# Layer 1's convolution taps from GpSimd, the step bias in softplus, and two products moved between engines

## The diff under test

- The 5 rows of taps and bias (`taps1`) are loaded on all 128 partitions, already tiled so in memory, instead of on one partition with four rows spread by TensorE (`spread_taps`). The load moves behind that of `pb2`.
- GpSimd multiplies the taps by the projection's weights, one half of the channels at a time; before, VectorE did it, two taps at a time. GpSimd also halves layer 1's context (before: ScalarE) and makes `D*u` of layer 0 (before: ScalarE).
- `dt_proj_b` is the bias operand of ScalarE's softplus, in two halves; the matmuls that put it into PSUM (`dt_bias`) are gone, for both layers. Layer 0's two halves lie in two banks.
- Both halves of layer 1's input projection stand together behind the first spreads; before, one stood ahead of the product `D*u` and one behind the second spread.
- Layer 1's tanh, `u` (k = 1 to k = 4 on VectorE), projections and the layer norm's application stand some states later in layer 0's loop.
- The warm-up matmuls ahead are 4, 9, 1 instead of 4, 10, 3.

```diff
-WARM_FIRST = [4, 10, 3]
+WARM_FIRST = [4, 9, 1]
...
+            pool.wait_ge(sm("u_ready0"), NH)
+            pool.tensor_tensor(prod[:, 2], us[0], chan[:, 0, :, cb_D:cb_D + 1].broadcast_to([P, NH, L]), ALU.mult).then_inc(sm("Du_ready"), 1)
             inverse_root(1)
+            pool.wait_ge(sm("ld_b2"), 16)
+            pool.tensor_tensor(ctxw[1], ctxw[1], halves[:, 0:1].broadcast_to([P, LP]), ALU.mult).then_inc(sm("ctx1_halved"), 1)
+            pool.wait_ge(sm("ld_taps1"), 16)
+            for h in range(NH):
+                z = slice(h * P, (h + 1) * P)
+                pool.tensor_tensor(taps1[:, 0:DC, z], taps1[:, 0:DC, z], inw[1][:, z].unsqueeze(1).broadcast_to([P, DC, P]), ALU.mult
+                                   ).then_inc(sm("taps1_ready"), 1)
...
-                act_e.wait_ge(sm(f"pre_done{ly}"), 1)
-                A(delta[ly], z_of(ly), ACT.Softplus).then_inc(sm(f"delta_ready{ly}"), 1)
+                for h in range(NH):
+                    act_e.wait_ge(sm(f"pre_done{ly}"), h + 1 if ly == 0 else NH)
+                    A(delta[ly][:, h], PS[:, dt_bank[ly][h], h * L:(h + 1) * L], ACT.Softplus, bias=chan[:, ly, h, cb_dt:cb_dt + 1]).then_inc(sm(f"delta_ready{ly}"), 1)
...
-            act_e.wait_ge(sm("ld_b2"), 16)
-            A(ctxw[1], ctxw[1], ACT.Copy, scale=0.5).then_inc(sm("ctx1_halved"), 1)
-
-            for h in range(NH):
-                act_e.wait_ge(sm("u_ready0"), h + 1)
-                ins = A(prod[:, 2, h], us[0][:, h], ACT.Copy, scale=chan[:, 0, h, cb_D:cb_D + 1])
-            ins.then_inc(sm("Du_ready"), 1)
             take_proj(0)
...
-                if k == 0:
+                if k == 2:
                     conv_tanh(1)
-                if k == 2:
+                if k == 4:
                     act_e.wait_ge(sm("nmr_ready"), 1)
...
-                if k == 4:
+                if k == 7:
                     take_proj(1)
...
             warm_up(WARM_FIRST[1])
-            spread_taps()
             pe.wait_ge(sm("ld_b1"), 16)
             x_proj(0)
-            pe.wait_ge(sm("ld_b2"), 16)
-            dt_bias(0)
             warm_up(WARM_FIRST[2])
             pe.wait_ge(sm("ld_dt"), 16)
             dt_proj(0)
@@
             spread_B0(0)
             spread_C0(0)
-            pe.wait_ge(sm("ctx1_halved"), 1)
-            pe.wait_ge(sm("taps1_ready"), 2)
-            in_proj1(0)
+            pe.wait_ge(sm("ld_b2"), 16)
             pe.wait_ge(sm("Du_ready"), 1)
...
+            pe.wait_ge(sm("delta_ready0"), NH)
+            spread_C0(1)
             spread_B0(1)
-            pe.wait_ge(sm("delta_ready0"), 1)
-            spread_C0(1)
-            in_proj1(1)
+            pe.wait_ge(sm("ctx1_halved"), 1)
+            for h in range(NH):
+                pe.wait_ge(sm("taps1_ready"), h + 1)
+                in_proj1(h)
...
-            make_taps(0)
             v.wait_ge(sm("ld_b1"), 16)
             norm_stats(xs, NT)
             split_bc(0)
-            make_taps(1)
...
-                if k == 1:
+                if k == 4:
                     make_u(1)
```

More of the change, by code:

```diff
@@ L116, in flamingo_gated_block @@
         rnd = sb("rnd", [P, 1])
-        halves = sb("halves", [1, L])
+        halves = sb("halves", [P, L])
         htap = sb("htap", [P, NH, DC + 1])
@@ L166, in flamingo_gated_block @@
         combB = work[:, 3].rearrange("p (i t) -> p i t", i=2)
-        taprow = sb("taprow", [1, DC + 1, DI])[:].rearrange("p c d -> p (c d)")
-        taps1 = sb("taps1", [P, DC, DI])
+        taps1 = sb("taps1", [P, DC + 1, DI])
         stage = [sb(f"stage{i}", [P, FW])[:] for i in range(2)]
@@ L198, in pickrow @@
             return onehot[:, n:n + 1].broadcast_to([3 * BC, P])
-        def z_of(ly):
-            return PS[:, dt_bank[ly], :].rearrange("p (h t) -> p h t", h=NH)
         S = {}
@@ L223, in raw_of @@
             return raw[:, s % NRAW]
-        in_bank, xp_bank, dt_bank, sum_bank = ((0, 1), (5, 7)), (2, 7), (3, 5), (7, COMB, COMB)
+        in_bank, xp_bank, dt_bank, sum_bank = ((0, 1), (5, 7)), (2, 7), ((3, 5), (5, 5)), (7, COMB, COMB)
         block = ctx.enter_context(nc.Block())
@@ L235, in _ @@
                 sp.dma_start(onehot[i * BC:(i + 1) * BC], a["identb"][0:BC, 0:BC]).then_inc(sm("ld_sel"), 16)
-            sp.dma_start(taprow.rearrange("p (c d) -> p c d", c=DC + 1), a["taps1"][0:1]).then_inc(sm("ld_taps1"), 16)
             sp.dma_start(pb2[:], a["pb2"][:, 0:PB2A]).then_inc(sm("ld_b2"), 16)
+            sp.dma_start(taps1[:], a["taps1"]).then_inc(sm("ld_taps1"), 16)
             sp.dma_start(hadw[:], a["pb2"][:, PB2A:]).then_inc(sm("ld_had"), 16)
@@ L295, in yacc @@
                 pool.tensor_tensor(y1[:], y1[:], prod1, ALU.add).then_inc(sm("yacc1"), 1)
+            pool.wait_ge(sm("ld_a"), 16)
+            pool.wait_ge(sm("u_ready0"), NH)
+            pool.tensor_tensor(prod[:, 2], us[0], chan[:, 0, :, cb_D:cb_D + 1].broadcast_to([P, NH, L]), ALU.mult).then_inc(sm("Du_ready"), 1)
             inverse_root(1)
+            pool.wait_ge(sm("ld_b2"), 16)
[5 more added lines that the diff above has]
+                                   ).then_inc(sm("taps1_ready"), 1)
             pool.wait_ge(sm("du_ready0"), 1)
@@ L434, in _ @@
             tables("exp_and_others")
-            act_e.wait_ge(sm("delta_ready0"), 1)
+            act_e.wait_ge(sm("delta_ready0"), NH)
             exp_dA(0, 0)
@@ L450, in _ @@
                     ins.then_inc(sm("z_ready"), 1)
-                if k == 3:
+                if k == 5:
                     act_e.wait_ge(sm("z_ready"), 1)
@@ L505, in _ @@
             A(probs[:], left[:], ACT.Exp).then_inc(sm("pexp_ready"), 1)
-            act_e.wait_ge(sm("delta_ready1"), 1)
+            act_e.wait_ge(sm("delta_ready1"), NH)
             tanh_gate(0)
@@ L582, in in_proj0 @@
                               ).then_inc(sm("in_done0"), 1)
[L584 to L589, removed]
             def in_proj1(h):
@@ L595, in in_proj1 @@
                     pe.matmul(PS[:, in_bank[1][h], 0:L], taps1[:, c, z], ctxw[1][:, c:c + L], start=(c == 0), stop=False)
-                pe.matmul(PS[:, in_bank[1][h], 0:L], taprow[:, DC * DI + h * P:DC * DI + (h + 1) * P], halves[:], start=False, stop=True
+                pe.matmul(PS[:, in_bank[1][h], 0:L], taps1[0:1, DC, z], halves[0:1], start=False, stop=True
                           ).then_inc(sm("conv_done1"), 1)
@@ L604, in x_proj @@
                 ins.then_inc(sm(f"proj_done{ly}"), 1)
[L606 to L610, removed]
             def dt_proj(ly):
@@ L614, in dt_proj @@
                 for h in range(NH):
-                    ins = pe.matmul(PS[:, dt_bank[ly], h * L:(h + 1) * L], dtw[:, ly, h * P:(h + 1) * P], dtlo[:],
-                                    start=False, stop=(h == NH - 1), skip_group_check=True)
-                ins.then_inc(sm(f"pre_done{ly}"), 1)
+                    pe.matmul(PS[:, dt_bank[ly][h], h * L:(h + 1) * L], dtw[:, ly, h * P:(h + 1) * P], dtlo[:], start=True, stop=True
+                              ).then_inc(sm(f"pre_done{ly}"), 1)
             def spread_B0(m):
@@ L696, in _ @@
                     ysum(k - 2)
-                if k == 3:
+                if k == 7:
                     x_proj(1)
-                if k == 5:
-                    dt_bias(1)
-                if k == 6:
+                if k == 9:
                     dt_proj(1)
@@ L910, in split_bc @@
                 v.tensor_tensor(CS[ly][lo], R0[lo], CS[ly][lo], ALU.subtract).then_inc(sm(f"bc_ready{ly}"), 1)
[L912 to L917, removed]
             def make_du(ly):
-                v.wait_ge(sm(f"delta_ready{ly}"), 1)
+                v.wait_ge(sm(f"delta_ready{ly}"), NH)
                 v.tensor_tensor(du[ly], delta[ly], us[ly], ALU.mult).then_inc(sm(f"du_ready{ly}"), 1)
@@ L977, in _ @@
             split_bc(0)
-            make_taps(1)
-            v.wait_ge(sm("rstd_ready"), 1)
-            v.scalar_tensor_tensor(out=nmr[:], in0=mv[:, :, 0], scalar=-1.0, in1=rstd[:], op0=ALU.mult, op1=ALU.mult).then_inc(sm("nmr_ready"), 1)
             make_du(0)
@@ L984, in _ @@
                 bmul_first(k)
+            v.wait_ge(sm("rstd_ready"), 1)
+            v.scalar_tensor_tensor(out=nmr[:], in0=mv[:, :, 0], scalar=-1.0, in1=rstd[:], op0=ALU.mult, op1=ALU.mult).then_inc(sm("nmr_ready"), 1)
             for k in range(DS + 1):
```

## The program it belongs to

```python
x = einsum('bld,ed->bel', ctx, in_proj_w)              # 128 -> 256 channels
xc = causal_conv(x, conv_w)                            # 4 taps for each channel
u = silu(xc + conv_b)
dt_low, B, C = split(einsum('bdl,ed->bel', u, x_proj_w), [8, 24])
dt = softplus(dt_proj_w @ dt_low + dt_proj_b)
A = -exp(A_log)                                        # 256 channels x 16 states
state = state * exp(dt * A) + (dt * u) * B             # for each position
y = einsum('bdn,bn->bd', state, C) + D * u
return y * silu(layernorm(x_layer_input))
```

## The kernel as it stood

| what | value |
|---|---|
| median of 3 runs | 212.84 us (212.78 to 213.54) |
| the profiled execution's own time | 213.82 us |
| span of its slowest core (5); of all 8 | 211.9 us; 209.4 to 211.9 us |
| mean granted TensorE clock, core 5; core 3 | 0.984; 1.000 |
| busy on core 5: PE, DVE, ACT, POOL | 94%, 70%, 44%, 46% |
| chain that ended last, by engine | PE 82%, DVE 9%, issue 3%, ACT 2% |

### Its profile

The page is one execution under the profiler, slowest core; times in us unless marked ns, Lnnn a source line. Parts: engine busy times, 40 slices in busy tenths (PEclk is TensorE's granted clock), DMA queues, the critical chain, the costliest instruction groups (busy, mean ns, idle before and its releaser), DMA issues.

```text
span 211.9 us, 2818 instructions; the slowest of 8 cores (209.4 to 211.9 us)
## 1 busy us (share of the span) xinstructions
PE 200.1 (94%) x1015; PEld 165.7 (78%) x1015; DVE 147.8 (70%) x239; ACT 94.3 (44%) x190; POOL 96.5 (46%) x79
## 2 busy tenths in 40 slices
PE   6999799868999999999999999999999999998894
PEld 5877477546788888888888888888888888866682
DVE  0667899996495884757488476476466468787883
ACT  4637796984216343156332332332336336531231
POOL 1010768570103965655755655655655656051300
PEclk9969889999999999999999999999999999999999
DMA  5999980000000295444434196425410000000000
GB/s 135 241 304 335 348 308 5 0 0 3 0 0 0 79 362 205 151 143 146 156 130 158 58 357 201 172 109 166 130 66 0 0 0 3 0 0 0 0 3 25
DMA packets 4927, 23.83 MB, mean 112 GB/s; under 512 B 809, under 2 KB 937, under 8 KB 4530
## 3 DMA queue, kind: packets, MB, share of 16 engines
q1 hardware_dynamic: 4914, 23.66, 33.6%
HBM read 23.53 MB, written 0.13 MB: 112 GB/s over the span
## 4 chain that ended last, share of the span: by engine, by line
PE 82%; DVE 9%; issue 3%; ACT 2%; DMA 1%; POOL 1%; POOLq 1%; DVEq 0%; ACTq 0%
PE banks L735 39%; PE banks L750 20%; PE banks L653 5%; PE banks L573 2%; PE banks L595 2%; DVE hs L942 2%; DMA pa<-in_pa 1%; DVE prod L954 1%; PE banks L609 1%; PE banks L603 1%; PE banks L615 1%; PE banks L581 1%; PE banks L588 1%; PE banks L642 1%; PE banks L626 1%
## 5 line engine op out<-in xcount | busy, mean ns | idle before, releaser
L735 PE MATMUL banks<-zt,raw 128*128 128x256 f32 x384 | 87.1, 380 | 0.0
L735 PEld LDWEIGHTS banks<-zt,raw 128*128 128x128 f32 x384 | 72.1, 190 | 9.3
L312 POOL TENSOR_TENSOR work<-work 128x512 f32<-128x512 f32 x22 | 37.3, 1697 | 54.3 <-DVE work L1044 54.3
L287 POOL TENSOR_TENSOR dBu<-du,BCs 128x512 f32<-128x512 f32 x30 | 41.7, 1402 | 14.4 <-ACT BCs L379 14.4
L750 PE MATMUL banks<-raw,work 128*128 128x256 f32 x192 | 45.0, 379 | 0.0
L1043 DVE SCALAR_TENSOR_TENSOR work<-work,banks 128x512 f32<-128x512 f32 x24 | 16.5, 686 | 37.1 <-ACT work L499 37.1
L499 ACT ACTIVATE work<-banks 128x512 f32<-128x512 f32 x24 | 14.3, 597 | 60.9 <-PE banks L735 60.9
L750 PEld LDWEIGHTS banks<-raw,work 128*128 128x128 f32 x192 | 36.4, 190 | 5.0
L942 DVE TENSOR_TENSOR_SCAN hs<-dA,dBu 128x512 f32<-128x512 f32 x16 | 21.5, 1345 | 2.6 <-POOL dBu L287 2.6
L653 PE MATMUL banks<-prod,pb 128*128 128x256 f32 x64 | 18.1, 410 | 1.9 <-DVE prod L954 1.9
L942 DVE TENSOR_TENSOR_SCAN hs<-banks,dBu 128x512 f32<-128x512 f32 x16 | 19.3, 1212 | 0.2 <-ACT banks L398 0.2
(11 more groups left out here) (189 smaller groups left out, 193.5 us busy)
## 6 DMA issues: line engine op xcount, KB each, us to landing
raw<-in_experts SPq DMA_DIRECT2D x24, 768.0 KB, 5.4
stage<-in_wffn SPq DMA_DIRECT2D x3, 1024.0 KB, 9.1
pb<-in_pb SPq DMA_DIRECT2D x1, 489.5 KB, 5.6
pb<-in_pb SPq DMA_DIRECT2D x1, 360.0 KB, 4.8
pa<-in_pa SPq DMA_DIRECT2D x1, 306.5 KB, 3.1
hadw<-in_pb SPq DMA_DIRECT2D x1, 256.0 KB, 6.5
out<-u SPq DMA_DIRECT2D x1, 128.0 KB, 1.7
onehot<-in_identb SPq DMA_DIRECT2D x3, 2.0 KB, 3.4
```

Source lines behind the costliest of these rows:

```text
L287: pool.tensor_tensor(dBu[:, n % NB], du[ly], Bs[:, m % 2, k % 2:k % 2 + 1, :].broadcast_to([P, NH, L]), ALU.mult).then_inc(sm("bmul_done"), 1)
L312: pool.tensor_tensor(av, av, combB[:, c % 2:c % 2 + 1, :].broadcast_to([P, SB, L]), ALU.mult).then_inc(sm("wmul_done"), 1)
L735: ins = pe.matmul(PS[:, 2 * g + s % 2, b * L:(b + 1) * L], w4[:, k, g, b * P:(b + 1) * P], xT[:, k, :], start=(k == 0), stop=(k == KD - 1))
```

## A guess before measuring

The bound was taken to be layer 0's serial path: u, projection, softplus, dt*u, VectorE's scans. Gains of 4.7 us (core 5) and 2.8 (core 3), with 1.3 for stall, gave span 208.3; plus 0.9, 209.2 us, range 207.3 to 211.4.

## Measured

About level: a run takes 0.46% more time than it did.

The changed kernel takes 214.70 us (median of 11 runs) beside 213.59 us for the kernel before on the same chip (11 runs): ratio 1.0046, 95% interval 1.003 to 1.0063. It is slower by about 1 us; 209.2 us were forecast.

The account below looks back on a forecast made before the run.

Parts of the forecast that it names:

- a scan phase 2.8 to 4.7 us earlier: Third scan of layer 0, less 0.84 us for making u: 4.7 us gained on core 5, 2.8 us on core 3.
- Time won ahead of the end of the scans arrives in full: From the end of the scans on, TensorE's experts are nearly gapless, so time won earlier should reach the end in full.
- softplus ends near 12.3 us: Layer 0's path on core 5: with tap spreading gone, projection ends near 10.5 us and softplus near 12.3.
- the splitting of B and C, 1.4 us, sets the start: Before dt*u on core 5: this splitting sets its start; first scan near 15.0 us instead of 19.29.
- Some core will again have a low clock: TensorE: the slowest core decides and some core has a low clock; 1.3 us counted for VectorE's stall.
- Both halves of the projection ahead of the spread of B: TensorE, some 4.7 us in a row before the fifth state's spread; at half clock VectorE stalls 1.5 to 2 us.
- 3.4 had been counted: Layer 0's scans on core 5: the first was forecast near 15.0 us and the third near 18.4.
- 0.9 us between the slowest span and the time: Last term: 0.9 us added to the slowest span of about 208.3 us, giving 209.2 us.
- The 208.3 us: Forecast slowest core span, with 1.3 us counted for VectorE's stall, before the 0.9 us between span and time.
- the bad case: One core's clock falls for the whole block, GpSimd's taps come late, scans lose their gain: about 213.5 us; slower overall: 0.04.

## Review

### Why the prediction was wrong

It forecast 209.2 us, from a scan phase 2.8 to 4.7 us earlier; measured were 214.70 us, 1 us more than before. The main cause: on the serial path from u to the first scan, VectorE now waits for GpSimd's long multiplications, 2.3 us (the splitting of B and C takes 3.8 us instead of 1.5), and behind it TensorE is idle for 3.5 us and its granted clock falls to half (0.50 in 15 to 20 us on core 0). With GpSimd's two multiplications of 1.3 us each cut into eight short ones and nothing else altered, the kernel took 212.79 us instead of 214.63, faster than the 213.80 us of the kernel before. On core 0 the first scan started at 17.52 us, nearly where it did before (17.68), although softplus was done 2.5 us earlier. Nearly as large, and separate, is the order on TensorE: with only the second half of layer 1's projection put behind the next spread of B, cores 0 to 3 gained 2.15 us.

- *Time won ahead of the end of the scans arrives in full.* Right: from the seventh scan's start to the end there are 181.1 us, before, after and on core 0 in every variant; the additional load of 640 KB cost nothing. The same holds for time lost.
- *The projection no longer waits for the spreading of the taps; softplus ends near 12.3 us.* Right in mechanism and nearly in size: it ends at 12.97 us on core 0, where u was complete at 9.96 us, 0.4 us later than on the core that was counted (9.57).
- *Then the splitting of B and C, 1.4 us, sets the start, and the first scan starts near 15.0 us.* This is the step that failed. The duration was taken from rows in which GpSimd was idle, while the change puts 2.6 us of GpSimd's multiplications on SBUF, and 0.6 us of halving ahead of them, beside just these instructions. The splitting took 3.8 us, and the first scan started at 17.52 us on core 0. With the multiplication held back until dt*u was made, the splitting took 1.8 us and the scan started at 15.21 us.
- *Some core will again have a low clock; 1.3 us were added for the stall that this would cause.* The clock was treated as something that happens to some core. It happened to all: behind the idle 3.1 to 3.5 us it was 0.50 to 0.69 in 15 to 20 us on all eight cores, and 1.00 on all eight once nine warm-up matmuls filled the gap, which brought cores 0 to 3 from 211.8 to 210.1 us with the splitting as slow as before. Taking the wait away did not restore it everywhere: with the multiplication held back, TensorE's weight loads were idle for 1.3 to 1.5 us and the clock was still 0.56 to 0.87 on five cores.
- *Both halves of the projection ahead of the spread of B leave almost no slack; 1.5 to 2 us of stall at half clock.* The mechanism was right and its size too small: on core 0 VectorE waits 1.43 to 1.50 us ahead of the fifth scan at full clock, 2.92 us at half. At full clock, with the taps later, the two halves took 5.0 us instead of 4.7 (15.58 to 20.57) and the scan came 2.47 us behind the start of the spread; above all the third scan follows the first after 2.83 us, where 3.4 had been counted, so that the fifth wants its operands sooner.
- *0.9 us between the slowest span and the time.* This was misread: it sets the median of three executions (212.84 us) against the span of another, slower one (211.9 us, whose own time was 213.82). Within one execution the difference is 1.9 us there and 1.7 to 2.1 us in every other one on record, so 1.0 us of the miss lies in this term. The 208.3 us ahead of it don't follow from the counts either: 211.9 less 4.7 plus 1.3 is 208.5.
- *The price of 213.5 us for the bad case*, in which the clock falls on one core and GpSimd's taps come late, had late taps in the way, not a VectorE that waits for GpSimd; even so the measured time lies above it. The range ended at 211.4 us although this case had been written down.

The balance: with the taps later and the halves apart, cores 0 to 3 had a median span of 207.15 us, 2.95 us under the kernel before (210.1), which is in the forecast range of gains. The gain of removing the spreading and the bias from the path was real, and 4.65 us were lost again on top of it: 2.5 to the wait for GpSimd and what followed from it, 2.15 to the order.

### What to carry to other kernels

Work moved to an idle GpSimd was not free here, because VectorE had casts within SBUF and a subtraction of two SBUF tensors beside it; products with one input in PSUM kept their 0.64 us. A duration from a trace holds only with the same neighbour at work, so look up what the change makes run beside each instruction of the critical path. Where both must run, put the long GpSimd instruction behind the critical VectorE ones, or cut it short: the wait was as long as the instruction in progress. When a path gets shorter, recount what feeds the stage behind it: TensorE's program order became the next limit here.

### What was not expected of the hardware

Between GpSimd's back-to-back instructions the waiting VectorE instruction gets in: with the tap multiplication in eight short ones the cast ends after 0.45 us while GpSimd's eight stretch over 4.09 us. And TensorE's clock is not told by the length of the gap alone. With the tap multiplication held back and the halves of the projection apart, cores 0 and 1 of one execution run nearly the same timeline, with 1.53 and 1.51 us of idle weight loads ahead of the spread of B, and yet differ in 15 to 20 us (first core 0, then core 1; busy time of PE, PEld, DVE, ACT and POOL, granted clock, DMA share, GB/s):

```profile
15.00:20.00 5.00, 4.88 (x18) 3.35 (x17) 5.00 (x7) 3.12 (x8) 4.12 (x4) 0.69 1.00 341
...
15.00:20.00 5.00, 4.66 (x24) 3.39 (x22) 5.00 (x7) 4.36 (x11) 4.89 (x5) 1.00 0.99 320
```

The eight tap matmuls take 3.03 us on the one and 1.89 us on the other. What tells them apart was not tried.
